# A decoder layer on eight cores: the recurrent layer's steps in a written order, and a different turn ratio on TensorE

**Trace summary.** The page is one execution under the profiler, slowest core; times in us unless marked ns, Lnnn a source line. Parts: engine busy times, 40 slices in busy tenths (PEclk is TensorE's granted clock), DMA queues, the critical chain, the costliest instruction groups (busy, mean ns, idle before and its releaser), DMA issues.

```text
span 628.9 us, 8460 instructions; the slowest of 8 cores (613.3 to 628.9 us)
## 1 busy us (share of the span) xinstructions
PE 565.5 (90%) x3233; PEld 387.4 (62%) x3233; DVE 392.6 (62%) x784; ACT 246.8 (39%) x466; POOL 138.0 (22%) x113
## 2 busy tenths in 40 slices
PE   7979899998969778799899888898897999999997
PEld 2768687686657424334445433233345999999996
DVE  5794575858875755768557492628135566666664
ACT  2531232132102356655601038362734454555431
POOL 0531131041131113201010000000001466565520
PEclk9989799999979987978999969889898999999999
DMA  6400200000042053120102601122000244544400
GB/s 216 116 8 1 58 2 1 1 1 0 2 117 43 1 142 94 50 77 1 50 2 68 158 0 30 41 66 71 2 1 17 81 132 146 146 147 147 134 26 30
DMA packets 33006, 38.11 MB, mean 61 GB/s; under 512 B 7665, under 2 KB 25660, under 8 KB 32956
## 3 DMA queue, kind: packets, MB, share of 16 engines
q1 hardware_dynamic: 32351, 37.46, 21.2%
q10 hardware_dynamic: 608, 0.04, 0.1%
HBM read 33.11 MB, written 4.38 MB: 60 GB/s over the span
## 4 chain that ended last, share of the span: by engine, by line
PE 53%; DVE 20%; ACT 4%; issue 2%; DMA 2%; POOL 1%; SPq 0%; DVEq 0%
PE late_PS L1752 10%; PE late_PS L1736 10%; DVE late_mx L2308 6%; PE late_PS L1644 6%; PE late_PS L1773 3%; PE late_PS L1622 3%; PE late_PS L1591 3%; PE late_PS L1325 2%; ACT late_pt L1930 2%; PE late_PS L1655 2%; PE late_PS L1490 2%; PE late_PS L1607 2%; DVE late_oT L2337 1%; PE late_PS L1768 1%; PE late_PS L1448 1%
## 5 line engine op out<-in xcount | busy, mean ns | idle before, releaser
L2602 POOL TENSOR_TENSOR late_w<-late_w_in,late_w 128x512 fp32r<-128x512 f32 x64 | 82.2, 1285 | 98.7 <-ACT late_w L1959 98.5
L2308 DVE TENSOR_REDUCE late_mx<-late_PS 128x2 f32<-128x308 f32 (+3 forms) x112 | 75.5, 733 | 39.4 <-PE late_PS L1595 26.3
L1930 ACT ACTIVATE late_pt<-late_PS 128x384 f32<-128x384 f32 (+3 forms) x192 | 81.4, 521 | 44.3 <-PE late_PS L1622 30.2
L1736 PE MATMUL late_PS<-late_h,late_w 128*128 128x384 f32 x384 | 79.2, 342 | 0.0
L1752 PE MATMUL late_PS<-late_mid,late_w 128*128 128x384 f32 x384 | 77.9, 338 | 0.6 <-DVE late_mid L2482 0.6
L1736 PEld LDWEIGHTS late_PS<-late_h,late_w 128*128 128x128 f32 x384 | 69.1, 192 | 0.6 <-issue 0.6
L1752 PEld LDWEIGHTS late_PS<-late_mid,late_w 128*128 128x128 f32 x384 | 68.0, 190 | 1.3 <-DVE late_mid L2482 0.8
L2480 DVE CAST late_mid<-late_PS 128x384 fp32r<-128x384 f32 x64 | 35.6, 557 | 45.2 <-ACT late_PS L1970 45.1
L1970 ACT ACTIVATE late_PS<-late_PS,late_eb 128x384 f32<-128x384 f32 x64 | 35.6, 556 | 67.9 <-PE late_PS L1736 67.9
L1591 PE MATMUL late_PS<-late_keys,late_qs 96*128 96x154 bf16 (+1 forms) x224 | 46.9, 321 | 12.4 <-DVE late_mx L2308 7.6
L1622 PE MATMUL late_PS<-late_qs,late_keys 99*128 99x384 bf16 (+3 forms) x192 | 52.0, 358 | 6.6 <-ACT late_pt L1930 4.6
(11 more groups left out here) (255 smaller groups left out, 872.4 us busy)
## 6 DMA issues: line engine op xcount, KB each, us to landing
late_w_in<-in_L_ffn_e_w SPq DMA_DIRECT2D x64, 256.0 KB, 3.4
late_xq_store<-late_parts SPq DMA_DIRECT2D x4, 384.0 KB, 2.8
late_qs<-late_xq_store SPq DMA_DIRECT2D x8, 192.0 KB, 3.6
late_k_store<-late_parts SPq DMA_DIRECT2D x4, 384.0 KB, 2.5
late_keys<-late_k_store SPq DMA_DIRECT2D x8, 192.0 KB, 3.5
late_shares<-late_w_store SPq DMA_DIRECT2D x8, 192.0 KB, 3.7
late_w_mamba<-in_L_attn_in_proj_w SPq DMA_DIRECT2D x2, 512.0 KB, 7.6
late_w_mamba<-in_L_attn_A_proj_w SPq DMA_DIRECT2D x1, 1024.0 KB, 8.2
```

What stands on the lines that cost most here:

```text
L1736: m = nc.tensor.matmul(banks(use)[:, i * w:(i + 1) * w], w1[:, load % 2, k, a, f * P:(f + 1) * P], h2[:, k, bb, c0:c0 + w], start=(k == 0 ...
L1930: nc.scalar.activation(pt[0:ksz, index % PTS, j0 % 2:j0 % 2 + per, a:w], banks(use)[0:ksz, 0:per * w].rearrange("p (j k) -> p j k", j=per) ...
L2308: nc.vector.tensor_reduce(mx[:, unit(s, n) % 2, t, j0:j0 + per], src, AX.X, ALU.max).then_inc(evicted["dve"], 1)
L2602: nc.gpsimd.tensor_tensor(piece_to(load, i, 1), piece_from(load, i), piece_to(load, i, 0).bitcast(F32), ALU.subtract).then_inc(lo_made, 1)
```

**Starting point.**

- time, median of 3 runs: 631.96 us (630.18 to 633.18)
- profiled execution: 632.84 us, span of its slowest core (7, late) 628.9 us
- late cores 1, 3, 5, 7, spans: 628.0, 627.2, 627.9, 628.9 us
- early cores 0, 2, 4, 6, spans: 613.8, 613.3, 616.0, 618.5 us
- core 7, busy share: TensorE 90%, VectorE 62%, ScalarE 39%, GpSimd 22%
- chain that ended last, core 7: TensorE 53%, VectorE 20%, ScalarE 4%
- line 1768 (matmuls that nothing reads): 33.1 us in 135
- line 1773 (the same, in a bank that a step is about to use): 37.5 us in 161

**Computes.**

```python
def liquid_scan(x_in, a_mod, a_base, B_in, C_in):
    def step(h, inp):
        a_t, b_t, c_t, x_t = inp
        h = a_t[:, :, None] * a_base * h + b_t[:, None, :] * x_t[:, :, None]
        y_t = jnp.einsum('bdn,bn->bd', h, c_t)
        return (h, y_t)
...
# _L0_attn_ref: the recurrent layer
xz = rmsnorm(x, norm_w) @ in_proj_w
x_in, z = jnp.split(xz, 2, axis=-1)
x_in = silu(x_in)
a_mod = sigmoid(x_in @ A_proj_w + A_proj_b)
B_in, C_in = x_in @ B_proj_w, x_in @ C_proj_w
y = liquid_scan(x_in, a_mod, sigmoid(A_base), B_in, C_in)
return residual + ((y + D * x_in) * silu(z)) @ out_proj_w
...
# reference: three layers, each on the normed result of the one before
x = x + recurrent(_layernorm(x))
x = x + context_attention(_layernorm(x), ctx_1024)   # 16 heads, 154 context tokens
x = x + block(_layernorm(x))                          # causal attention, then top-2 of 8 experts
```

**Modification.** The three woven streams of the recurrent layer (`early`, `latter`, `scan`) are replaced by one list: a head for quarters 0 and 1 in `mamba`, then `quarter(q)`, in which the projections of quarters q + 1 and q + 2 and the decay stages of q + 1 have fixed places between the steps of quarter q. `m_J` of the second scan now comes behind the first `m_y`; `m_A`, `m_bc`, `m_z`, `m_turn` and `m_in` of later quarters stand between `m_U`, `m_J` and `m_y`. The weight of the layer against the context attention's stream goes from 8 to 1, so both are 1. A `busy` step without a key waits for `table_made` to reach 3. The computation and the number of real matmuls stay the same; how many `busy` matmuls there are is worked out by the planner.

```diff
-A_FIRST = 1
-
-BC_FIRST = 0
 ...
-MAMBA_FIRST, SCAN_FIRST, LATE_FIRST = 8, 6, 2
+MAMBA_FIRST = 1
 ...
-    def early(self, q):
 ...
-    def latter(self, q):
 ...
-    def scan(self, q):
 ...
-    def mamba_head(self):
 ...
-        yield from weave(self.clock, (scans(), SCAN_FIRST), (lates(), LATE_FIRST), (earlies(), 1.0))
 ...
+    def turn_in(self, q):
         done = yield from self.through("act", "m_turn", q)
         if q > 0:
             self.work("pool", WORK_US["m_x_parts"], "m_x_parts", q, after=self.clock.run("act", 0.6))
+        self.turned = done
+        yield 1, 0.0

+    def take_in(self, q):
+        done = yield from self.through("act", "m_in", q, after=self.turned)
+        if q > 0:
             done = self.work("pool", WORK_US["xin_parts"], "xin_parts", q, after=self.clock.run("act", 1.0))
         self.channels[q] = done
 ...
         yield 2, 0.0
 
 
 ...
+    def gate(self, q):
+        yield from self.through("act", "m_z", q)
+        self.clock.run("act", TABLE)
         yield 1, 0.0

+    def tokens(self, q):
+        self.work("dve", WORK_US["m_xs"], "m_xs", q)
+        self.clock.run("dve", 0.75)

+    def decay(self, q, stage):
+        self.decayed = self.work("dve", WORK_US["m_decay"], "m_decay", q, stage, after=self.decayed)
 
 

     def mamba(self):
 
 ...
         done = self.work("dve", 1.3, "m_stats", 0, after=LANDED)
         yield 2, self.clock.run("pool", 1.7, done)
         done = self.work("dve", WORK_US["m_norm"], "m_norm", 0)
         yield 3, done
+        self.tokens(0)
+        self.work("dve", WORK_US["tables"], "tables")
+        self.clock.run("pool", 1.1, self.work("dve", 2.6, "m_stats", 1))
+        yield from self.turn_in(0)
+        yield from self.take_in(0)
+        for name, act, pool in zip(WEIGHT_PARTS, (1.0, 1.9, 0.3), (2.3, 4.5, 0.5)):
+            self.clock.run("pool", pool, self.work("act", act, "w_parts", name))
+        self.decayed = yield from self.through("act", "m_A", 0, after=self.channels[0])
+        self.work("dve", WORK_US["m_norm"], "m_norm", 1)
+        self.tokens(1)
+        self.tables = self.clock.run("dve", 0.8, self.work("pe", 0.3, "tabU"))
+        self.warm = self.spare = True
+        yield 0.3, 0.0
+        self.decay(0, 0)
+        yield from self.gate(0)
+        yield from self.turn_in(1)
+        self.decay(0, 1)
+        yield from self.take_in(1)
+        yield from self.through("act", "m_bc", 0)
+        self.decay(0, 2)
+        yield from self.gate(1)
+        spread = yield from self.through("dve", "m_rep", 0)
+        self.decay(0, 3)
+        done = yield from self.through("act", "m_A", 1, after=self.channels[1])
+        for q in range(self.share.quarters):
+            spread, done = yield from self.quarter(q, spread, done)

+    def quarter(self, q, spread, channels):
+        here, ahead, P1 = q + 1 < self.share.quarters, q + 2 < self.share.quarters, KI // KP - 1
+        yield 0.0, self.decayed
+        turned = yield from self.through("act", "m_zT", q)
+        yield 1, spread
+        yield from self.through("dve", "m_G", q)
+        yield 1, turned
+        weights = self.work("pool", WORK_US["m_W"], "m_W", q, 0)
+        done = yield from self.through("dve", "m_U", q, 0)
+        first = self.work("dve", WORK_US["m_scan"], "m_scan", q, 0, after=max(done, weights))
+        first = self.work("act", WORK_US["m_H"], "m_H", q, 0, after=first)
+        weights = self.work("pool", WORK_US["m_W"], "m_W", q, 1)
+        done = yield from self.through("dve", "m_U", q, 1)
+        second = self.work("dve", WORK_US["m_scan"], "m_scan", q, 1, after=max(done, weights))
+        self.work("dve", 1.2, "m_fold", q)
+        if here and q > 0:
+            channels = yield from self.through("act", "m_A", q + 1, after=self.channels[q + 1])
+        turned = yield from self.through("act", "m_J", q, 0, after=first)
+        second = self.work("act", WORK_US["m_H"], "m_H", q, 1, after=second)
+        if here:
+            yield from self.through("act", "m_bc", q + 1)
+            self.decayed = channels
+            self.decay(q + 1, 0)
+        yield 1, turned
+        yield from self.through("dve", "m_y", q, 0)
+        if ahead:
+            self.tokens(q + 2)
+        turned = yield from self.through("act", "m_J", q, 1, after=second)
+        if here and q > 0:
+            yield from self.gate(q + 1)
+        if here:
+            self.decay(q + 1, 1)
+        if ahead:
+            yield from self.turn_in(q + 2)
+        yield 1, turned
+        done = yield from self.through("dve", "m_y", q, 1)
+        if here:
+            self.decay(q + 1, 2)
+        if ahead:
+            yield from self.take_in(q + 2)
+        if here:
+            spread = yield from self.through("dve", "m_rep", q + 1)
+            self.decay(q + 1, 3)
+        yield 1, done
+        yield from self.through("dve", "m_out", q, after=done)
+        return spread, channels
 
 
 ...
     def busy(count, key):
         if key is None:
+            pe.wait_ge(table_made, 3)
             for _ in range(count):
```

More of the change, by code:

```diff
@@ L380, in __init__ @@
         self.rows_ready, self.pv_ready, self.stored, self.fetched = {}, {}, {}, {}
-        self.done = {of: 0 for of in ("first", "rows", "keys", "second", "raw", "end", "mixture", "early", "prepared", "routed")}
+        self.done = {of: 0 for of in ("first", "rows", "keys", "second", "raw", "end", "mixture", "routed")}
         self.h2_ready = {}
-        self.tables, self.channels = NEVER, {}
+        self.tables, self.channels, self.decayed, self.turned = NEVER, {}, 0.0, 0.0
         self.pe_end, self.spare, self.warm = 0.0, False, False
@@ L512, in latter @@
         yield 2, 0.0
-    def scan(self, q):
-        yield 0.0, lambda: 0.0 if self.done["prepared"] > q else NEVER
-        spread = yield from self.through("dve", "m_rep", q)
+    def gate(self, q):
+        yield from self.through("act", "m_z", q)
+        self.clock.run("act", TABLE)
         yield 1, 0.0
[L519 to L542, removed]
@@ L545, in mamba @@
-    def mamba(self):
[L547 to L563, removed]
-        yield from weave(self.clock, (scans(), SCAN_FIRST), (lates(), LATE_FIRST), (earlies(), 1.0))
@@ L571, in mamba_head @@
         yield 3, done
-        yield from self.early(0)
+        self.tokens(0)
[6 more added lines that the diff above has]
+        self.decayed = yield from self.through("act", "m_A", 0, after=self.channels[0])
```

**Forecast.** The prediction took the order of dependent steps across engines as the bound on late cores' recurrent quarters. It counted 12 us from quarters plus about 4 minus 3, 13 us off 632: 619 us, range 606 to 633 us.

**Outcome.** The kernel now needs 3.4% less time.

The changed kernel takes 611.20 us, median of 4 runs (607.96 to 613.04), against 632.57 us before: a ratio of 0.9658, 95% interval 0.9605 to 0.9712, 21.4 us faster. The profiled execution took 610.97 us. Executions in which the cores of one die were granted a lower clock than those of the other die are left out of every comparison; it is one execution of the kernel before (641.93 us) and two of four of the last experiment (646.76 and 672.22 us, one die at 0.79 to 0.89).

The account below looks back on a forecast made before the run.

Parts of the forecast that it names:

- Direction and bound: Late cores, recurrent quarters 1 to 3: dependent steps' order across engines bounds; useful matmuls replace idle ones; faster 0.70.
- upper bound of 22 us: Late cores, 120 to 203 us: idle matmuls 16.2 plus waits 1.4, 1.8 and 4.8 us, minus what falls twice.
- 4 us for each of three quarters: Late cores, recurrent quarters 1 to 3: filled gaps save 12 us, with VectorE able to take about half.
- minus 3 us, vector work will delay the scans: Recurrent layer: the context attention's earlier vector work delays scans and takes 3 us off the gain.
- strongest counter: At equal turns attention steps sit ahead of the recurrent chain; experts start 6 us later, 638 us; slower 0.18.
- about 4 us from the attention's earlier start: Late cores: attention preparation and first scores begin while the recurrent layer still runs, gaining about 4 us.
- Early cores begin to set the end: Early cores, 10 to 15 us ahead before, run one quarter less, gain less and begin to end last.

Follow-up runs that it names:

- the last experiment: The changed kernel with the context attention's scores held in the planner until the recurrent layer's last m_out is listed; 617.94 and 618.52 us.

**Why the prediction was right, and which of its terms were too small.**

The main cause has two parts, both on the late cores (1, 3, 5, 7), which ended last. First, the recurrent layer ends 14.2 us earlier, with the last quarter's output step `m_out` at 188.6 us on the mean, before at 202.8 us. Second, the context attention's first scores run among the last quarter's steps, at 177.7 us, before at 201.2 us. Together the experts begin 25.3 us earlier (453.5 us, before 478.8 us). With the scores held until the layer was listed, the experts began at 464.2 us and the kernel took 618 us: 14.6 of the 25.3 us were there without early scores, 10.7 us came with them. Some of the 10.7 us may be the clock: in the first 46 us of the attention core 7 was granted 0.89 in the changed kernel and 0.80 with the scores held, and the two were not separated. Both parts of the change, the order and the turns, are needed. With the written order alone the kernel took 627.1 us (ratio 0.990), with the equal turns alone 641.0 us (1.011), with both 611.2 us (0.966). Added up, the parts alone would have given nothing: minus 1.0% and plus 1.1%, against minus 3.4% together.

**Direction and bound: right, though not for the idle matmuls of the last quarter.** The prediction said that the recurrent layer's quarters are bound by the order of dependent steps, and that projections would take the place of idle matmuls (those that nothing reads). With the next quarter's 6.0 us decay projection put back ahead of the scan, 4.3 us of idle matmuls stood in its place and the fourth `m_out` of the late cores came 6.2 us later, at 194.9 us. The idle matmuls went from 8.4 to 2.5 us in the second quarter and from 6.5 to 1.9 us in the third; in the fourth they stayed (9.0 and 8.8 us on core 7). Its upper bound of 22 us was for the time from 120 us to the fourth `m_out`, the last two quarters, though one of the waits in it (1.4 us at 113.8 us) lies before that, and the gain was counted for three quarters. These last two became 16.7 us shorter on core 7, within the bound.

**Term "4 us for each of three quarters": right for one, too small for two.** On the mean of the late cores it was 4.2, 6.7 and 10.7 us, 21.5 us together. The prediction let VectorE fill about half of its idle time (13.8, 10.6 and 12.5 us on core 7), and 7.2, 4.8 and 8.2 us of it went. So the reading was near, and the 4 us were set lower than it allowed. The last quarter lost a wait of 4.8 us and the low clock behind it: `m_U` of that quarter took 6.28 us before and 3.61 us after, the same matmuls, with the granted clock of the quarter at 0.91 and 1.00.

**Term "minus 3 us, vector work will delay the scans": about right.** With the written order alone the late cores took 99.7 us from the first to the fourth `m_out`, with equal turns added 103.2 us, 3.4 us more. The third quarter pays: 37.2 us against 31.4 us. There VectorE norms the attention's tokens for 2.67 us between the two scans, and the second scan starts 6.9 us behind the first instead of 4.9 us. The first scores cost nothing: the fourth quarter took 28.4 us with them among its steps and 28.4 us with them held. It is the mechanism that the prediction named as its strongest counter, and with the old woven streams it is large: there, at equal turns, the fourth `m_out` moved from 202.8 to 234.0 us, the experts began 6.8 us later, and the kernel took 641 us, where the prediction had 6 us and 638 us. Why the written order bears equal turns and the woven streams do not is not shown; a likely reading is that the streams lose turns to the attention one by one, while the written order keeps its steps together.

**A cost that the prediction didn't have: the head.** The first `m_out` of the late cores came 7.3 us later (78.2 to 85.5 us). The written order alone put it at 89.2 us, and the equal turns gave 3.7 us back. VectorE normed the second tokens ahead of the constants that a transpose on TensorE needs, and TensorE sat idle for 5.2 us on core 7. With these two steps swapped the first `m_out` was back at 78.6 us and the kernel took 606.7 us.

**Term "about 4 us from the attention's earlier start": the one most mis-sized.** The experts' start moved by 25.3 us, 11.1 us more than the fourth `m_out`, and holding the scores cost 10.7 us of that. The turns for the attention's preparation matter too: with the written order and the old weight the fourth `m_out` was as early (188.9 us), but the scores came at 199.5 us, 1.7 us earlier than before, and of 14 us gained in the layer only 7 us reached the experts.

**Early cores begin to set the end: right, and a cap on the gain.** In all four runs an early core ends last. The latest early core was at 609.4 us on the mean, the latest late core at 605.1 us. In the profiled executions the early cores went from 615.4 us to 605.6 us on the mean, more than their scores (5.0 us earlier) would give; their experts began 9.3 us earlier, and where the other 4 us in the attention come from stays open. So 3 us more on the late cores, as with the decay projection put back, hardly show in the time.

The forecast for the late cores adds up to 13 us, and 25 us came: 21.5 us from the quarters with the delay by vector work already in them, minus 7.3 us in the head, plus 11.1 us from the attention's earlier start. The time shows 21.4 us of it since the early cores end last. That it lies within the range owes something to luck: the missed head and the cap by the early cores took back part of what two terms had too small.

**What to carry to other kernels.**

When a chain of dependent steps has a wait on another engine, put independent matmuls of the next round behind the step that starts that wait, not ahead of it: here that was worth 6.2 us at the end of the layer. Look at the start of the next stage and not only at the end of this one: 14 us in the layer were 7 us there or 25 us, by what the other queues held. Two changes of an order may only pay together, so a part that alone is worth nothing or costs 1% is not yet a part to drop. With cores of unequal shares, list the ends of both kinds: once the other kind ends last, further gains on the first are not in the time.

**What the runs showed of the hardware.**

In the changed kernel VectorE's norm of the second tokens (TENSOR_SCALAR, twice 128x256 f32) took 4.21 us on core 7, from 23.47 to 27.68 us, where the same pair on the first tokens, at 8.92 us with GpSimd idle, took 0.73 us. GpSimd's subtraction of 128x2048 had started at 23.29 us and ended at 27.11 us. The Trainium skill, page "SBUF — State Buffer", section "Who interferes with whom", says that VectorE's `tensor_scalar` can run in a mode that needs the pair of ports it shares with GpSimd, that whichever starts first keeps the pair for its whole instruction, and that the other blocks fully. The trace agrees: VectorE's pair of steps started 0.18 us behind GpSimd's and ended 0.57 us behind it. A transpose on TensorE needed constants that VectorE makes behind this pair, so some 3.5 of its 5.2 us of idle time come from it, an estimate from 4.21 minus 0.73 us.

Cores with the same program end at different times, beside different granted clocks: early core 6 ended at 600.3 us with a mean clock of 0.957, early core 4 at 609.5 us with 0.941, in the same execution. One place where they part is the second quarter of the recurrent layer. Late cores 1 and 7 both sat idle for 2.5 us ahead of the same transposes on TensorE; behind it the 16 matmuls of `m_U` took 5.17 us on core 1 and 3.61 us on core 7, and the quarter 39.2 us at a granted clock of 0.91 and 36.0 us at 1.00.
